# Rotary attention: products spread between groups of transposes, two tiles ahead, and part of the key stack built by GpSimd

## The edit

TensorE's order becomes regular: inside each tile's four groups of transposes, the rotary product of the tile two ahead stands behind the second group, and a third of the next chunk's query/key/value products (in the last tile of a chunk instead the input transposes of the chunk after the next) behind the third group. ScalarE's and VectorE's programs are reordered to match. Three operations on the key stack leave VectorE: two fp16 copies, and a subtraction that made the low parts of the other half. GpSimd makes these parts with four fp16 copies from the finished query stack (the low parts are copied from `rot_q`, which holds the same values). The key groups wait for GpSimd's semaphore `rkeys_ready`.

```diff
--- before.py
+++ after.py
@@ -443,6 +443,7 @@
         r_psum = sem("r_psum")
         r_taken = sem("r_taken")
         rstack_ready = sem("rstack_ready")
+        rkeys_ready = sem("rkeys_ready")
         rT_psum = sem("rT_psum")
         rT_act = sem("rT_act")
         first_psum = sem("first_psum")
@@ -468,6 +469,16 @@
         def rep(ap, n):
 
             return ap.unsqueeze(1).broadcast_to([ap.shape[0], n, *ap.shape[1:]])
+
+
+        def both_halves(stack, at, w):
+
+            return stack.rearrange("p h (a w) -> p h a w", a=2)[:, :, :, at:at + w]
+
+        def own_half(stack, at, w, other):
+
+            halves = stack.rearrange("p (g k) (a w) -> p g (k a) w", k=2, a=2)
+            return halves[:, :, 1:3, at:at + w] if other else halves[:, :, 0:4:3, at:at + w]
 
 
         @block.sync
@@ -586,8 +597,17 @@
 
 
 
+            for n in range(NT):
+                rq, rk = rot_q[:, n % 2, :, :], rot_k[:, n % 2, :, :]
+                high = rq[:, :, R_HI:R_HI + RD]
+                pool.wait_ge(rstack_ready, n + 1)
+                pool.tensor_copy(own_half(rk, R_HI, RD, 0), high.rearrange("p (g k) w -> p g k w", k=2))
+                pool.tensor_copy(both_halves(rk, R_LO, RD // 2), high.rearrange("p h (a w) -> p h a w", a=2))
+                for a in range(2):
+                    low = rq[:, :, R_LO + HALF * a:R_LO + HALF * a + RD // 2]
+                    ins = pool.tensor_copy(own_half(rk, R_HI + RD // 2 * a, RD // 2, 1), low.rearrange("p (g k) w -> p g k w", k=2))
+                ins.then_inc(rkeys_ready, 1)
             pool.wait_ge(v_ready, 3 * NC)
-            pool.wait_ge(rstack_ready, NT)
             pool.memset(vgrp, 0.0).then_inc(os_clear, 1)
             pool.wait_ge(os_clear, 2)
             for g in range(HG):
@@ -1032,44 +1052,48 @@
                 pe.wait_ge(r_taken, c * TPC + (t + 1))
                 pe.matmul(ps[5 + t % 2], rot_xnT[c % 2][:, t * P:(t + 1) * P], r_wr[:, :], start=True, stop=True).then_inc(r_psum, 1)
 
-            def rot_qkv(c):
-                transposed(6, c)
-                if c > 0:
-                    pe.wait_ge(v_ready, 2 * NC + c)
-                for t in range(TPC):
-                    for j in range(3):
-                        mm = pe.matmul(ps[2 + j][:, t * P:(t + 1) * P], rot_xnT[c % 2][:, t * P:(t + 1) * P],
-                                       r_wqkv[:, j * D:(j + 1) * D], start=True, stop=True)
-                mm.then_inc(qkv_psum, 1)
+            def rot_qkv(c, third):
+                if c == NC:
+                    return
+                if third == 0:
+                    transposed(6, c)
+                    if c > 0:
+                        pe.wait_ge(v_ready, 2 * NC + c)
+                for n in range(TPC * third, TPC * third + TPC):
+                    t, j = divmod(n, 3)
+                    mm = pe.matmul(ps[2 + j][:, t * P:(t + 1) * P], rot_xnT[c % 2][:, t * P:(t + 1) * P],
+                                   r_wqkv[:, j * D:(j + 1) * D], start=True, stop=True)
+                if third == 2:
+                    mm.then_inc(qkv_psum, 1)
 
             def rot_transposes(c, t):
                 pe.wait_ge(rstack_ready, c * TPC + (t + 1))
                 for v in range(4):
                     pe.wait_ge(rT_act, c * (4 * TPC) + (4 * t + v + 1))
+                    if v == 2:
+                        pe.wait_ge(rkeys_ready, c * TPC + (t + 1))
                     stack = (rot_q, rot_k)[v // 2]
                     for h in range(8):
                         mm = pe.transpose(ps[(1, 7)[v % 2]].bitcast(F16)[:, h * P:(h + 1) * P], stack[:, t % 2, 8 * (v % 2) + h, :],
                                           ident16[:, :])
                     mm.then_inc(rT_psum, 1)
+                    if v == 1 and c * TPC + t + 2 < NT:
+                        rotary((c * TPC + t + 2) // TPC, (t + 2) % TPC)
+                    if v == 2:
+                        if t < TPC - 1:
+                            rot_qkv(c + 1, t)
+                        elif c + 2 < NC:
+                            front(6, c + 2)
 
             front(6, 0)
-            rot_qkv(0)
+            for third in range(3):
+                rot_qkv(0, third)
             rotary(0, 0)
+            rotary(0, 1)
+            front(6, 1)
             for c in range(NC):
-                more = c + 1 < NC
-                rotary(c, 1)
-                rot_transposes(c, 0)
-                if more:
-                    front(6, c + 1)
-                rotary(c, 2)
-                rot_transposes(c, 1)
-                if more:
-                    rot_qkv(c + 1)
-                rotary(c, 3)
-                rot_transposes(c, 2)
-                if more:
-                    rotary(c + 1, 0)
-                rot_transposes(c, 3)
+                for t in range(TPC):
+                    rot_transposes(c, t)
             pe.sem_inc(xT_psum, 1)
             pe.wait_ge(rT_act, 4 * NT + 2)
 
@@ -1347,13 +1371,13 @@
                     act.wait_ge(rT_psum, c * (4 * TPC) + (4 * t + v + 1 + 8))
                     act.activation((RQ, RK)[v // 2][:, 8 * (v % 2):8 * (v % 2) + 8, c * CT + t * P:c * CT + (t + 1) * P],
                                    ps[(1, 7)[v % 2]].bitcast(F16).rearrange("p (h t) -> p h t", h=8), ACT.Copy).then_inc(rT_act, 1)
+                    if t == TPC - 1 and v == 2 and c + 2 < NC:
+                        rot_front(c + 2)
 
             rot_front(0)
+            rot_front(1)
             for c in range(NC):
-                rot_copies(c, 0)
-                if c + 1 < NC:
-                    rot_front(c + 1)
-                for t in range(1, TPC):
+                for t in range(TPC):
                     rot_copies(c, t)
             act.sem_inc(xT_ready, 1)
 
@@ -1948,15 +1972,6 @@
             steps.mark(dve.tensor_scalar(r_br, r_br, S_ROT, None, ALU.mult))
             steps.wait()
 
-            def both_halves(stack, at, w):
-
-                return stack.rearrange("p h (a w) -> p h a w", a=2)[:, :, :, at:at + w]
-
-            def own_half(stack, at, w, other):
-
-                halves = stack.rearrange("p (g k) (a w) -> p g (k a) w", k=2, a=2)
-                return halves[:, :, 1:3, at:at + w] if other else halves[:, :, 0:4:3, at:at + w]
-
             def rot_take(c):
                 heads = qk_of[c % 2]
                 dve.wait_ge(qkv_psum, c + (NC * 3 + 1))
@@ -1985,28 +2000,25 @@
                 steps.mark(dve.tensor_copy(own_half(rk, Q_HI, DH, 0), k3.rearrange("p (g k) d -> p g k d", k=2)))
                 steps.mark(dve.tensor_copy(rk[:, :, Q_LO:Q_LO + DH], k3))
                 steps.wait()
-                dve.tensor_copy(own_half(rk, R_HI, RD, 0), rq[:, :, R_HI:R_HI + RD].rearrange("p (g k) w -> p g k w", k=2))
                 steps.mark(dve.tensor_tensor(both_halves(rq, R_LO, RD // 2), r3.rearrange("p h (a w) -> p h a w", a=2),
                                              rq[:, :, R_HI:R_HI + RD].rearrange("p h (a w) -> p h a w", a=2), ALU.subtract))
                 dve.tensor_tensor(rq[:, :, Q_LO:Q_LO + DH], q3, rq[:, :, Q_HI:Q_HI + DH], ALU.subtract)
                 dve.tensor_tensor(own_half(rk, Q_HI, DH, 1), k3.rearrange("p (g k) d -> p g k d", k=2),
-                                  rk[:, :, Q_LO:Q_LO + DH].rearrange("p (g k) d -> p g k d", k=2), ALU.subtract)
-                steps.done(dve.tensor_tensor(own_half(rk, R_HI, RD, 1), r3.rearrange("p (g k) w -> p g k w", k=2),
-                                             rq[:, :, R_HI:R_HI + RD].rearrange("p (g k) w -> p g k w", k=2), ALU.subtract))
-                dve.tensor_copy(both_halves(rk, R_LO, RD // 2), rq[:, :, R_HI:R_HI + RD].rearrange("p h (a w) -> p h a w", a=2)).then_inc(rstack_ready, 1)
+                                  rk[:, :, Q_LO:Q_LO + DH].rearrange("p (g k) d -> p g k d", k=2), ALU.subtract).then_inc(rstack_ready, 1)
+                steps.wait()
+                dve.wait_ge(rstack_ready, c * TPC + t + 1)
 
             front(6, 0)
+            front(6, 1)
             rot_take(0)
             for c in range(NC):
-                more = c + 1 < NC
-                rot_stack(c, 0)
-                if more:
-                    front(6, c + 1)
-                rot_stack(c, 1)
-                rot_stack(c, 2)
-                if more:
+                for t in range(TPC - 1):
+                    rot_stack(c, t)
+                if c + 2 < NC:
+                    front(6, c + 2)
+                rot_stack(c, TPC - 1)
+                if c + 1 < NC:
                     rot_take(c + 1)
-                rot_stack(c, 3)
             dve.sem_inc(xn_ready, 1)
 
             turn = 0
```

## What the kernel has to compute

```python
def _L1_attn_b_ref(x, Wq, bq, Wk, bk, Wv, bv, Wr, br, Wo, bo):
...
    q = (x @ Wq + bq).reshape(B, S, H, Dh)
    k = (x @ Wk + bk).reshape(B, S, H, Dh)
    v = (x @ Wv + bv).reshape(B, S, H, Dh)
    r = (x @ Wr + br).reshape(B, S, H, Dr)
    q = jnp.concatenate([q, r], axis=-1)
    k = jnp.concatenate([k, r], axis=-1)
    scale = 1.0 / math.sqrt(Dh + Dr)
    scores = jnp.einsum('bqhd,bkhd->bhqk', q * scale, k)
    attn = jax.nn.softmax(scores, axis=-1)
    out = jnp.einsum('bhqk,bkhd->bqhd', attn, v).reshape(B, S, H * Dh)
    return out @ Wo + bo
...
x = x + _L0_attn_a_ref(_layernorm(x), ...)
x = x + _L0_ffn_ref(_layernorm(x), ...)
x = x + _L0_attn_b_ref(_layernorm(x), ...)
x = x + _L0_ffn_ref(_layernorm(x), ...)
x = x + _L1_attn_a_ref(_layernorm(x), ...)
x = x + _L1_ffn_ref(_layernorm(x), ...)
x = x + _L1_attn_b_ref(_layernorm(x), ...)
x = x + _L1_ffn_ref(_layernorm(x), ...)
```

## Where the time went without the edit

| what | value |
| --- | --- |
| median of 3 runs | 2142.67 us (2141.48 to 2142.83) |
| profiled execution, its own time | 2141.66 us |
| its span in the profile | 2139.6 us |
| granted TensorE clock, mean of the span | 0.918 of full speed |
| TensorE busy with matmuls | 1751.2 us (82%) |
| VectorE busy | 1310.7 us (61%) |
| ScalarE busy | 1372.6 us (64%) |
| GpSimd busy | 33.7 us (2%) |

### Its profile

One profiled execution on the slowest core, in us unless ns is written; L12 is line 12 of the kernel. 1 busy time (PEld: TensorE's weight loads), 2 busy tenths in 40 slices (PEclk: granted clock), 3 DMA queues, 4 the chain that ended last, 5 costly groups with the idle time before them and its releaser, 6 DMA issues.

```text
span 2139.6 us, 32662 instructions
## 1 busy us (share of the span) xinstructions
PE 1751.2 (82%) x12810; PEld 739.9 (35%) x12810; DVE 1310.7 (61%) x2352; ACT 1372.6 (64%) x1842; POOL 33.7 (2%) x82
## 2 busy tenths in 40 slices
PE   5867588888888785694696769999999999997388
PEld 4546311111111264563464522222222222222356
DVE  5585700000000274576897888999898999982687
ACT  1113599999999842313474717777777777776266
POOL 2000000000000000010000000000000000000000
PEclk9979899999999987796798979999999999999589
DMA  1000000000000000001000000000000000000100
GB/s 52 1 15 0 0 1 1 1 1 1 1 1 1 1 5 1 1 2 40 1 0 6 2 0 1 1 1 1 1 1 1 1 1 1 1 1 7 33 1 20
DMA packets 10525, 11.11 MB, mean 5 GB/s; under 512 B 1984, under 2 KB 8480, under 8 KB 10400
## 3 DMA queue, kind: packets, MB, share of 16 engines
q1 hardware_dynamic: 10400, 9.36, 1.5%
HBM read 8.25 MB, written 1.05 MB: 4 GB/s over the span
## 4 chain that ended last, share of the span: by engine, by line
PE 52%; ACT 19%; DVE 17%; issue 11%; DMA 0%; DVEq 0%; ACTq 0%; SPq 0%
ACT BIG L1259 14%; PE banks L1116 12%; PE banks L1138 11%; PE banks L1126 6%; PE banks L1012 3%; PE banks L996 2%; DVE W4K L2056 2%; DVE BIG L1848 2%; PE banks L656 2%; PE banks L846 2%; ACT probs L1375 1%; PE banks L607 1%; PE banks L931 1%; PE banks L935 1%; PE banks L821 1%
## 5 line engine op out<-in xcount | busy, mean ns | idle before, releaser
L1375 ACT ACTIVATE probs<-banks 128x512 f32<-128x512 f32 x1024 | 529.5, 604 | 185.2 <-PE banks L1116 183.8
L2034 DVE TENSOR_REDUCE W4K<-banks 128x2 f32<-128x1024 f32 x472 | 556.2, 1220 | 64.6 <-PE banks L1126 64.6
L1259 ACT ACTIVATE BIG<-banks 128x1536 f32<-128x1536 f32 x342 | 459.4, 1592 | 2.6 <-PE banks L684 2.5
L1116 PE MATMUL banks<-BIG 128*128 128x512 f16 x1024 | 308.7, 385 | 3.6 <-DVE W4K L2056 2.5
L696 PE MATMUL banks<-BIG 128*32 128x512 f32 x2048 | 275.8, 611 | 6.0 <-DVE W4K L1689 5.6
L1138 PE MATMUL banks<-probs,W4K 128*32 128x512 f32 x2048 | 273.0, 605 | 0.8 <-ACT probs L1375 0.6
L684 PE MATMUL banks<-BIG 32*128 32x512 f16 x1024 | 134.3, 387 | 61.8 <-ACT BIG L1259 61.6
L1116 PEld LDWEIGHTS banks<-BIG 128*128 128x128 f16 x1024 | 81.4, 97 | 289.3 <-ACT probs L1375 249.6
L1689 DVE COPY W4K<-banks 128x512 f32<-128x512 f32 x16 | 11.1, 691 | 268.0 <-PE banks L696 268.0
L1126 PE MATMUL banks<-BIG 64*128 64x512 f16 x944 | 146.8, 385 | 0.6
L1328 ACT ACTIVATE W4K<-banks 128x1024 f32<-128x1024 f32 x64 | 65.4, 1021 | 100.2 <-PE banks L996 93.3
(11 more groups left out here) (338 smaller groups left out, 1979.4 us busy)
## 6 DMA issues: line engine op xcount, KB each, us to landing
BIG<-in_m_w SPq DMA_DIRECT2D x2, 1024.0 KB, 5.5
BIG<-W4K SPq DMA_DIRECT2D x64, 1.0 KB
out<-X SPq DMA_DIRECT2D x1, 1024.0 KB, 5.1
a_proj<-in_a_proj SPq DMA_DIRECT2D x16, 1.0 KB
BIG<-in_f_B SPq DMA_DIRECT2D x1, 256.0 KB, 2.8
BIG<-in_f_A SPq DMA_DIRECT2D x1, 256.0 KB, 3.0
a_proj<-in_r_wr SPq DMA_DIRECT2D x1, 256.0 KB, 2.8
W4K<-in_r_br SPq DMA_DIRECT2D x1, 256.0 KB, 3.0
```

Source lines behind the costliest of these rows:

```text
L1116: pe.matmul(ps[score_bank(m)], RK[:, head, kt * P:(kt + 1) * P], RQ[:, head, i % NC * CT:(i % NC + 1) * CT], start=True, stop=True).then_i ...
L1259: act.activation(cprobs[:, m % CRING:m % CRING + w, :], banks[:, m % (2 * CW):m % (2 * CW) + w, :], ACT.Exp, scale=1.0 / (S_COS * S_COS * ...
L1375: act.activation(probs[:, kt % 2, j, :], ps[score_bank(m)], ACT.Exp, scale=1.0 / (S_ROT * S_ROT * (DH + RD) ** 0.5)).then_inc(rexp_done, 1)
L2034: dve.tensor_reduce(mxp[:, b % 2, col0:col0 + TPC * NC + 1:TPC * NC], banks[:, bank:bank + 2, :], AX, ALU.max).then_inc(ring_taken, 1)
```

## Measured

Run time stayed within half a per cent, down by 0.49%.

| | before | after |
| --- | --- | --- |
| median of 6 runs each | 2142.75 us | 2131.93 us |
| ratio after to before, 95% interval | | 0.9951 (0.994 to 0.9961) |
| span of the profiled execution | 2139.6 us | 2129.9 us |
| granted clock, mean of the span | 0.918 | 0.92 |
| VectorE busy | 1310.7 us | 1301.2 us |

The kernel became faster by 0.5%, 10.8 us by the medians. The stage can be timed by itself: from ScalarE's first copy of the normalized input (`rot_front(0)`) to the first score product. The two ends lie here in the timelines of before and of after.

The account below looks back on a forecast made before the run. Bound before by a loop through TensorE, VectorE and ScalarE, afterwards by the TensorE-ScalarE exchange: 0.44 us x 16 tiles = 7 us saved, about 1 us given back, sum 6 us; 2136.5 us expected, 2130 to 2142 in 8 of 10 cases.

Parts of the forecast that it names:

- The two parts of the change: Rotary preparation: spread products and feeding VectorE two tiles ahead take its wait off the path; VectorE also loses three of eleven operations.
- The tile's pace: TensorE-ScalarE exchange over two banks, products inside: estimated 4.9 us a tile, against 5.34 before.
- the forecast 7: Saving over the stage's sixteen tiles: 0.44 us x 16 = 7 us.
- The start of the stage: Start and end of the stage together: about 1 us of the saving given back, first groups still at the lower clock.
- GpSimd off the path: GpSimd's key-stack copies: about 2 us a tile, made two tiles ahead of need, so off the path.
- Its strongest case for a slower kernel: GpSimd needs 6 us a tile, third group waits 16 x 0.66 us: 2153 us; slower by over 0.2% had 0.14.
- Spreading the products: Query/key/value products spread over a chunk's tiles, a third (0.95 us) before the fourth group; no separate gain given.

## Afterwards

### Why the prediction had the mechanism right and the size too small

The main cause, as measured: before, each chunk of four tiles had VectorE's work on its path (the wait for twelve products in a row, then three stacks of 4.06 us), 21.37 us a chunk. The change made the stack shorter and moved the products ahead of need, so that TensorE and ScalarE exchange groups of transposes at their own pace, 18.25 us a chunk. A tile of it, 4.49 us, is a loop through one PSUM bank: 2.76 us on TensorE from the start of a tile's second group to that of its fourth, 0.65 us until ScalarE copies the fourth, and 1.08 us until the bank is free again. Four of them are 17.96 us; the other 0.28 us are GpSimd's copies, which hold up a chunk's first tile, and without most of these copies a chunk took 17.97 us. The stage shrank from 94.9 to 82.5 us, and the kernel from 2142.75 to 2131.93 us (ratio 0.9951, 0.994 to 0.9961).

- **The two parts of the change, right as one mechanism but not weighed.** The forecast put the gain on the new order and named the lighter stack only in passing. Each is worth about the same: with GpSimd's copies alone the kernel took 2136.01 us (stage 7.1 us shorter), with the new order alone 2135.53 us (stage 7.5 us shorter). Together they give 12.4 us and not 14.6, since behind both lies a third bound, the loop between TensorE and ScalarE. With the new order alone VectorE was the bound, at 19.24 us a chunk; with the copies alone 2.4 us of GpSimd stood on the path behind two stacks of each chunk.

- **The tile's pace, the term that was mis-sized.** The forecast added the pieces between ScalarE's first and fourth copy end to end, from the lengths of their rows (0.62, 1.08, 0.62, 0.95 and 0.62 us), and got 4.9 us a tile. The trace after shows 4.49 us: TensorE's pieces start 0.46, 0.91, 0.45 and 0.94 us apart and overlap at their ends, so that only the last one costs its full length. The Trainium skill (Trainium Kernel Development and Optimization, section Performance Expectations) says that matmul busy time is a bad metric for how close a kernel is to roofline, because matmuls are pipelined. This trace agrees that they are: a rotary product's row of 1.08 us ends 0.17 us after the next group has begun. Behind the last products the tile falls further, to ten copies in 9.27 us, 3.7 us a tile, which the forecast had at 4.9 too. Over the sixteen tiles, first copy to first score product, the saving was 82.37 - 71.57 = 10.8 us instead of the forecast 7. Both sides of the forecast's sum were too long, the new one by more: 16 x 5.34 is 85.4 us where the kernel before took 82.4, and 16 x 4.9 is 78.4 where the changed one took 71.6.

- **The start of the stage, wrong in sign.** The forecast gave 1 us back at start and end because the first groups run at the lower clock. Measured, the first stack's copy came 10.90 us behind the first input copy instead of 12.52, a gain of 1.6 us. 1.2 us of it is VectorE's first stack, shorter by the operations that left it: it ended 10.2 us behind the input copy instead of 11.4. The rest is TensorE: it now also had the next chunk's input transposes to do meanwhile, idled 2.94 us instead of 4.51, and did the sixteen transposes in 1.44 us (1.89 before). Its mean granted clock around them was 0.64 of full speed (1154 to 1156 us) against 0.53 (1154 to 1156.8), so the first groups still ran partly at the lower clock, but less than before. At the end of the stage the clock was 1.00 after the change (1217 to 1226 us) and 0.72 before (1232 to 1238), where the last two times sixteen transposes took 1.89 and 1.57 us.

- **Losses outside the stage, not foreseen.** In the profiled pair 2.7 us of the 12.4 were lost: the stage began 0.5 us later and the rest of the kernel took 2.2 us longer, 0.85 us of it in the first score products, which ran near the lower clock (0.53 of full speed against 1.00). Across the changed kernel and the four kernels with a part of it taken back or left out, the time from the first score product to the end lay between 901.0 and 903.7 us, without any change to that part of the program, and the 901.45 us of the kernel before lie within. So such losses are scatter; one trace of each kernel doesn't show whether between executions or between programs. It may be why 12.4 us in the stage show as 10.8 us in the medians; that this is also what the sixteen tiles saved is chance.

- **GpSimd off the path, right for the tile and not at the borders of chunks.** The forecast had about 2 us a tile for its copies; they took 2.3 us. Its strongest case for a slower kernel needed 6 us. With nearly all of GpSimd's copying taken away (which leaves out most rotary parts of the keys), the tile's pace stayed at 4.49 us. The stage became 1.2 us shorter, all of it where a new chunk begins and VectorE is not ahead; the forecast put nothing for this. The kernel took 2129.30 us, by the intervals not to be told from the changed one.

- **Spreading the products, a minor part.** With all twelve products in one tile again, but still ahead of need, a chunk took 19.07 us against 18.25 and the stage 2.5 us more; the kernel's 2132.63 us can't be told from 2131.93 by the intervals. Most of the gain, 9.95 of the stage's 12.4 us, was there with the products in one place. What share of it the lead of two tiles has by itself was not measured.

### What to carry to other kernels

When a stage alternates between three engines, write down for each the time it needs per tile when nothing holds it up (here 3.7 us for ScalarE, about 4.8 us for VectorE with the whole stack and its work per chunk shared out). A tile can't take less than the slowest of them, and with the work ordered ahead and the whole stack on VectorE it took just that. It can take more: where two engines hand a buffer back and forth, follow the loop through that buffer too, which here took 4.49 us with the lighter stack. Lightening an engine and reordering the work were worth less together here than the sum of each. Add pipelined matmuls by the distance of their starts, not by the length of their rows. Time a changed stage between two fixed points of the trace: 2.5 us were plain there and invisible in the median of a kernel of 2,130 us.

### What the runs showed of the hardware

GpSimd's copies and VectorE's casts slow each other. The cast of 1,024 elements took 693 ns before, 825 ns on average over the sixteen tiles of the changed kernel, in some of which it meets GpSimd's copies, and 711 ns when GpSimd copied a single column a tile. In the timeline of the changed kernel, where they meet and where they don't:

```profile
1183.36 0.69 DVE L1998 CAST probs<-W4K 128x1024 f16<-128x1024 f32 x1
...
1186.84 0.75 POOL L608 COPY probs<-probs 128x256 f16<-128x256 f16 x2
...
1192.05 0.61 POOL L605 COPY probs<-probs 128x512 f16<-128x512 f16 x1
1192.25 0.96 DVE L1998 CAST probs<-W4K 128x1024 f16<-128x1024 f32 x1
...
1192.61 1.26 POOL L608 COPY probs<-probs 128x256 f16<-128x256 f16 x2
```

The cast took 0.96 us instead of 0.69 and GpSimd's last two copies 1.26 us instead of 0.75. The Trainium skill (SBUF — State Buffer, section Who interferes with whom) says that VectorE in a 2-port mode, which casts can enter, and GpSimd share a port pair, and that the later one blocks until the first is done. The rows come near that and don't prove it: counted from 1192.66 us, where GpSimd's copy ends, a cast of 0.69 us would end at 1193.35, and its row ends at 1193.21. VectorE's four casts lost about 0.32 us a tile by it on average (1.74 against 1.42 us), and the normalizing operation on 128x128 fp32 went from 342 ns with GpSimd nearly idle to 440. Where they meet, this gives back most of what the lighter stack saves: from one stack's start to the next VectorE took 3.77 us (1191.53 to 1195.30), against 3.10 with GpSimd nearly idle (1192.42 to 1195.52 in that trace) and 4.06 with the whole stack before. It cost the stage at most the 1.2 us that taking the copies away gave back, because VectorE is not the bound of a tile here.
